# A selective scan with experts: two normalizations and part of the scan's input move from GpSimd to ScalarE

**Profile.** One profiled execution on the slowest core, in us unless ns is written; L12 is line 12 of the kernel. 1 busy time (PEld: TensorE's weight loads), 2 busy tenths in 40 slices (PEclk: granted clock), 3 DMA queues, 4 the chain that ended last, 5 costly groups with the idle time before them and its releaser, 6 DMA issues. The chain is left out here.

```text
span 1530.5 us, 19439 instructions
## 1 busy us (share of the span) xinstructions
PE 1286.7 (84%) x7072; PEld 970.4 (63%) x7072; DVE 849.1 (55%) x1193; ACT 860.2 (56%) x1446; POOL 1098.6 (72%) x650
## 2 busy tenths in 40 slices
PE   3878899879988998898899889969665599999991
PEld 1256677557666766766676666658554377777771
DVE  1256778767776777668677767858662011111113
ACT  1478778867766876676678578757631111111114
POOL 2179889899998999899999998898994222222223
PEclk9899999999989989999898999989886699999996
DMA  7101020102112010201211010121200232233317
GB/s 211 56 28 42 29 69 29 43 26 72 45 52 72 29 56 22 83 28 42 73 42 37 35 66 32 34 90 65 76 30 20 69 90 80 79 90 90 82 19 233
DMA packets 60228, 94.32 MB, mean 62 GB/s; under 512 B 8322, under 2 KB 46999, under 8 KB 60004
## 3 DMA queue, kind: packets, MB, share of 16 engines
q1 hardware_dynamic: 49860, 78.60, 15.7%
q0 software_dynamic: 10272, 14.47, 4.6%
HBM read 70.98 MB, written 27.63 MB: 64 GB/s over the span
## 5 line engine op out<-in xcount | busy, mean ns | idle before, releaser
L496 POOL TENSOR_TENSOR ch<-h,c_bc 128x1024 f32<-128x1024 f32 x256 | 607.8, 2379 | 69.0 <-DVE h L1157 65.5
L1157 DVE TENSOR_TENSOR_SCAN h<-decay,carry,banks 128x512 f32<-128x512 f32 x384 | 485.4, 1272 | 194.9 <-PE banks L875 133.4
L875 PEld LDWEIGHTS banks<-ident,uT 128*128 128x128 f32 x2048 | 259.7, 150 | 294.9 <-issue 205.1
L620 ACT ACTIVATE decay<-delta,nega 128x512 f32<-128x512 f32 x512 | 364.5, 716 | 135.8 <-DVE h L1157 134.9
L875 PE MATMUL banks<-ident,uT 128*128 128x128 f32 x2048 | 341.2, 293 | 95.4 <-POOL uT L484 43.2
L886 PE MATMUL banks<-ident,ch 128*128 128x128 f32 x2048 | 331.3, 290 | 9.6 <-POOL ch L496 6.4
L886 PEld LDWEIGHTS banks<-ident,ch 128*128 128x128 f32 x2048 | 263.1, 152 | 12.4 <-POOL ch L496 7.3
L601 POOL DMA_INDIRECT y_rows<-eo_w,gidx x40 | 61.8, 1545 | 240.5 <-DVE eo_w L1408 235.2
L1157 DVE TENSOR_TENSOR_SCAN h<-decay,banks 128x512 f32<-128x512 f32 x128 | 154.3, 1213 | 76.2 <-PE banks L875 56.2
L852 ACT ACTIVATE hid<-banks,b_sb 128x640 f32<-128x640 f32 x64 | 50.8, 793 | 244.5 <-PE banks L1131 244.5
L630 ACT ACTIVATE uT<-dxT_odd,bcT 128x512 f32<-128x512 f32 x192 | 130.1, 710 | 0.4
(11 more groups left out here) (137 smaller groups left out, 1525.8 us busy)
## 6 DMA issues: line engine op xcount, KB each, us to landing
c_bc<-c_rows SPq DMA_DIRECT2D x64, 512.0 KB, 3.7
w_even<-in_w_dram SPq DMA_DIRECT2D x8, 1024.0 KB, 8.8
w_odd<-in_w_dram SPq DMA_DIRECT2D x8, 1024.0 KB, 7.9
slot_rows<-rows POOLq DMA_DIRECT2D x1, 5160.0 KB
xg<-slot_rows SPq DMA_DIRECT2D x8, 645.0 KB, 4.3
x_in<-in_x_dram SPq DMA_DIRECT2D x8, 512.0 KB, 6.3
xb<-in_x_dram SPq DMA_DIRECT2D x8, 512.0 KB, 7.5
y_rows<-rows SPq DMA_DIRECT2D x8, 512.0 KB, 6.3
```

The source lines that it names most:

```text
L496: pool.tensor_tensor(ch[:, j % RC, :, :], h[:, k % RH:k % RH + 2, :], c_bc[:, q % RB, n % 2:n % 2 + 1, :].to_broadcast([P, 2, SEC]), ALU.m ...
L620: act.activation(decay[:, k % RD, :], delta[:, c % 2, g, :], ACT.Exp, scale=nega[:, n % NST, g:g + 1]).then_inc(decay_done, 1)
L875: mm = pe.transpose(u_ps[k % 2][:, tcol(i)], uT[:, n % 2, i, g * P:(g + 1) * P], ident[:, :])
L1157: dve.tensor_tensor_scan(h[:, k % RH, :], decay[:, k % RD, :], u_ps[k % 2], start, ALU.mult, ALU.add).then_inc(scans, 1)
```

**Timings so far.**

| | before |
|---|---|
| median of 3 runs | 1535.25 us (1529.77 to 1536.26) |
| the profiled execution, its own time | 1532.23 us |
| its span in the profile | 1530.5 us |
| TensorE matmul, busy | 1286.7 us (84%) |
| GpSimd, busy | 1098.6 us (72%) |
| ScalarE, busy | 860.2 us (56%) |
| VectorE, busy | 849.1 us (55%) |
| mean granted TensorE clock | 0.912 |

**Task.**

```python
# block 1, x: (2, 2048, 256); DI = 512 channels, 16 states
xn = (x - mu) * lax.rsqrt(var + 1e-05) * norm_w + norm_b
xi, z = split(einsum('bld,pd->blp', xn, in_proj_w))
xc = silu(causal_conv(xi, 4 taps) + conv_b)
xp = einsum('bli,pi->blp', xc, x_proj_w)
delta = softplus(xp[..., :1] * dt_w[:, 0] + dt_b)
Bp, Cp = xp[..., 1:17], xp[..., 17:]
dA = exp(delta[..., None] * -exp(A_log))
dB = delta[..., None] * Bp[:, :, None, :] * xc[..., None]
h = dA_t * h + dB_t ;  y_t = einsum('bdn,bn->bd', h, C_t)      # a scan over 2048 steps
y = (y + xc * D_skip) * silu(z)
x1 = layernorm(x + x + einsum('bli,di->bld', y, out_proj_w))
# block 2: 8 experts, top 2, 640 slots each
gates = softmax(x1 @ router_w + router_b);  dispatch the chosen rows to slots
y = sum over the chosen experts of gate * (gelu(x1 @ w1 + b1) @ w2 + b2)
out = layernorm(x1 + x1 + y)
```

**Modification.**

- Both normalizations, `(x - mean) * rstd`, go from GpSimd to ScalarE as `x * rstd + shift`. GpSimd makes `shift = -(mean * rstd)` for the four tiles of a section in two small instructions.
- The last tile of `uT` goes to ScalarE for even states. For odd states it stays on GpSimd, as a product of two tensors, one of them a column broadcast along the free axis, in place of a scaling by a number per partition.
- TensorE waits for the matching counts. In the last section some routing steps stand two steps later, and one dispatch more follows the loop.

```diff
+def by_scalar(n):
+    return QT * (n + 1) - by_pool(n)
+
+def by_pool(n):
+    return (n + 1) // 2
...
-            def normalise(s, i):
+            def front_shift(s):
                 pool.wait_ge(rstd1_done, s + 1)
-                pool.tensor_scalar(x_in[:, i, :], x_in[:, i, :], mv[:, i, 0:1], rstd[:, i:i + 1],
-                                   ALU.subtract, ALU.mult).then_inc(xn_done, 1)
+                pool.tensor_tensor(shift[:, :], mv[:, :, 0], rstd[:, :], ALU.mult).then_inc(shift1_made, 1)
+                pool.wait_ge(shift1_made, 2 * s + 1)
+                pool.tensor_scalar(shift[:, :], shift[:, :], -1.0, None, ALU.mult).then_inc(shift1_made, 1)
+
+            def back_shift(b):
+                pool.wait_ge(rstd2_done, b + 1)
+                pool.tensor_tensor(shift2[:, :], mv2[:, :, 0], rstd2[:, :], ALU.mult).then_inc(shift2_made, 1)
+                pool.wait_ge(shift2_made, 2 * b + 1)
+                pool.tensor_scalar(shift2[:, :], shift2[:, :], -1.0, None, ALU.mult).then_inc(shift2_made, 1)
...
             def make_uT(n):
...
-                if n % NST == 0:
+                if n % NST == 1:
                     wait_emptied(pool, "dxT", c, QT - 1)
                     wait_emptied(pool, "xpT", c)
                 least(pool, u_done, DG * (n - 1))
-                pool.tensor_scalar(uT[:, n % 2, QT - 1, :], dxT[c % 2][:, QT - 1, :],
-                                   bcT[:, c % 2, QT - 1, 2 + n % NST:3 + n % NST], None, ALU.mult)\
-                    .then_inc(uT_pool, 1)
+                pool.tensor_tensor(uT[:, n % 2, QT - 1, :], dxT[c % 2][:, QT - 1, :],
+                                   bcT[:, c % 2, QT - 1, 2 + n % NST:3 + n % NST].to_broadcast([P, DI]),
+                                   ALU.mult).then_inc(uT_pool, 1)
...
-            def make_x1(b, i):
-                if i == 0:
-                    pool.wait_ge(scattered, scattered_through(b - 1))
-                    least(pool, y_stored, 16 * b)
-                pool.wait_ge(rstd2_done, b + 1)
-                pool.tensor_scalar(rows[:, i, :, 0:DIM], xb[:, i:i + 1, :].to_broadcast([P, 2, DIM]),
-                                   mv2[:, i, 0:1], rstd2[:, i:i + 1], ALU.subtract, ALU.mult).then_inc(x1_done, 1)
...
-                    if k % DG == 0 and n + 1 < NST * NSEC:
+                    if k % DG == 0 and n % 2 == 0:
                         make_uT(n + 1)
...
-                        if c + 2 < NSEC and k in (22, 25, 28, 31):
-                            normalise(c + 2, (k - 22) // 3)
+                        if c + 2 < NSEC and k == 20:
+                            front_shift(c + 2)
...
-                        if b >= 0 and k in (59, 60, 61, 62):
-                            make_x1(b, k - 59)
+                        if b >= 0 and k == 58:
+                            back_shift(b)
...
-            for i in range(QT):
-                make_x1(LAST, i)
+            back_shift(LAST)
...
         @block.scalar
...
+            def normalise(s, i):
+
+                act.wait_ge(shift1_made, 2 * (s + 1))
+                act.activation(x_in[:, i, :], x_in[:, i, :], ACT.Identity, bias=shift[:, i:i + 1],
+                               scale=rstd[:, i:i + 1]).then_inc(xn_done, 1)
+
+            def make_x1(b, i):
+                if i == 0:
+                    act.wait_ge(scattered, scattered_through(b - 1))
+                    least(act, y_stored, 16 * b)
+                act.wait_ge(shift2_made, 2 * (b + 1))
+                act.activation(rows[:, i, :, 0:DIM], xb[:, i:i + 1, :].to_broadcast([P, 2, DIM]), ACT.Identity,
+                               bias=shift2[:, i:i + 1], scale=rstd2[:, i:i + 1]).then_inc(x1_done, 1)
...
+                    if n + 1 < NST * NSEC and k % DG == 2 and n % 2:
+                        make_uT(n + 1, QT - 1)
...
+                        if c + 2 < NSEC and k in (23, 25, 27, 29):
+                            normalise(c + 2, (k - 23) // 2)
...
-                        if b >= 0 and k == 57:
+                        if b >= 0 and k == 56:
                             back_rstd(b)
+                        if b >= 0 and k in (60, 61, 62, 63):
+                            make_x1(b, k - 60)
...
                 if g == 0:
-                    pe.wait_ge(uT_act, (QT - 1) * (n + 1))
-                    pe.wait_ge(uT_pool, n + 1)
+                    pe.wait_ge(uT_act, by_scalar(n))
+                    least(pe, uT_pool, by_pool(n))
```

More of the change, by code:

```diff
@@ L154, in build @@
         rstd = sb("rstd", [P, QT])
+        shift = sb("shift", [P, QT])
+        shift2 = sb("shift2", [P, QT])
         xnT = sb("xnT", [P, KD, SEC])
@@ L232, in build @@
         rstd1_done = sem("rstd1_done")
+        shift1_made = sem("shift1_made")
+        shift2_made = sem("shift2_made")
         xn_done = sem("xn_done")
@@ L535, in dispatch @@
                     rows[:, i, k, :], None, bounds_check=SLOTS - 1, oob_is_err=False).then_inc(scattered, 16)
-            for i in range(QT):
-                normalise(0, i)
+            front_shift(0)
             for g in range(DG):
                 make_dx(0, g)
-            for i in range(QT):
-                normalise(1, i)
-            make_uT(0)
+            front_shift(1)
             for c in range(NSEC):
@@ L572, in _ @@
                             dispatch(r, (k - 24) // 2)
-                        if k in (40, 41, 42, 43):
-                            make_x1(b, k - 40)
-                        if k == 51:
+                        if k == 40:
+                            back_shift(b)
+                        if k == 53:
                             gate_inputs(b)
-                        if k == 55:
+                        if k == 57:
                             gates(b)
-                        if k in range(56, 64, 2):
-                            dispatch(b, (k - 56) // 2)
-            for n in range(4, 2 * QT):
+                        if k in range(58, 64, 2):
+                            dispatch(b, (k - 58) // 2)
+            for n in range(3, 2 * QT):
                 dispatch(LAST - 1, n)
-            for i in range(QT):
-                make_x1(LAST, i)
+            back_shift(LAST)
             gate_inputs(LAST)
@@ L732, in _ @@
             front_rstd(0)
+            for i in range(QT):
+                normalise(0, i)
             take_halo(0)
@@ L762, in _ @@
                 take_dxT(0, i)
-            for i in range(QT - 1):
+            for i in range(QT):
                 make_uT(0, i)
             front_rstd(1)
+            for i in range(QT):
+                normalise(1, i)
             for c in range(NSEC):
@@ L831, in _ @@
                             back_rstd(b)
-                        if k in (46, 47):
-                            take_x1T(b, k - 46)
-                        if k == 52:
+                        if k in (42, 43, 44, 45):
+                            make_x1(b, k - 42)
+                        if k in (48, 49):
+                            take_x1T(b, k - 48)
+                        if k == 54:
                             gate_exps(b)
@@ L838, in _ @@
             back_rstd(LAST)
+            for i in range(QT):
+                make_x1(LAST, i)
             for k in range(KD):
@@ L1092, in _ @@
                             project_out(b, (k - 20) // 2, k % 2)
-                        if k in (45, 46):
-                            x1_T(b, k - 45)
-                        if k == 48:
+                        if k in (47, 48):
+                            x1_T(b, k - 47)
+                        if k == 50:
                             route(b)
-                        if k == 52:
+                        if k == 54:
                             count(b)
@@ L1349, in _ @@
                     else:
-                        if k in (16, 49):
+                        if k in (16, 51):
                             choose(r if k == 16 else b, 0)
                             choose(r if k == 16 else b, 1)
-                        if k in (17, 50):
+                        if k in (17, 52):
                             choose(r if k == 17 else b, 2)
@@ L1356, in _ @@
                             choose(r if k == 17 else b, 4)
-                        if k in (18, 51):
+                        if k in (18, 53):
                             choose(r if k == 18 else b, 5)
                             choose(r if k == 18 else b, 6)
-                        if k in (20, 53):
+                        if k in (20, 55):
                             place(r if k == 20 else b, 0)
@@ L1363, in _ @@
                             gate_sums(r if k == 20 else b, 0)
-                        if k in (21, 54):
+                        if k in (21, 56):
                             place(r if k == 21 else b, 2)
```

**Forecast.** GpSimd was taken to set the loop's pace, with TensorE close behind. From 1535 us, 75 for the loop and 7 for prologue and end were subtracted, giving 1453; the prediction was 1455 us, range 1410 to 1500.

**Effect.** New time over old: 0.9432, so faster.

| | before | after |
|---|---|---|
| median, us | 1532.51 (4 runs, 1528.2 to 1536.26) | 1445.91 (4 runs, 1441.84 to 1447.54) |
| ratio, 95% interval | | 0.9432 (0.9395 to 0.9468) |
| profiled span, us | 1530.5 | 1445.2 |
| GpSimd busy, us | 1098.6 | 870.9 |
| ScalarE busy, us | 860.2 | 929.3 |

The kernel is 5.7% faster. GpSimd lost 228 us of busy time, and the span became 85 us shorter. First the page's groups of instructions of the kernel after, which answer to the earlier trace rows; the columns are count, busy us and mean ns of one, and idle time before.

The account below looks back on a forecast made before the run.

Parts of the forecast that it names:

- GpSimd sets the pace, with TensorE close behind.: Loop over eight sections: GpSimd fullest, 136 to 142 us of each 150 us stretch; TensorE 109 to 134.
- The work removed: 216 us net.: GpSimd loses 102, 66 and 39 us of tiles and normalizations, 17 by cheaper products, gains 8; about 195 in the loop.
- the odd states' product: Odd states' input tiles on GpSimd: product of two tensors at 1.33 us against scaling at 1.60, about 17 us saved.
- The sixteen pairs of small products: Tiny products added by the change, an estimated 8 us in all.
- Not all of the 195 us comes back: 7%, 75 us.: Loop: TensorE, 89% busy in the fuller stretch, and ScalarE's crowded steps near section ends limit the gain to about 75 us.
- Some 9 us in each middle section and more in the last.: Split of the loop's gain: some 9 us per middle section, more in the last, where TensorE has less to do.
- ScalarE's 82 us.: Work added to ScalarE: 64 tiles at 0.71 us, normalizations 23 and 14 us; some 10 us per section.
- Prologue and end, 7 us.: After the loop, 8.25 us of GpSimd become about 3.5 on ScalarE; prologue saves about as little; together some 7 us.
- The rival, a late shift that holds back ScalarE's decays (1550 us).: Every section: ScalarE waits for lagging GpSimd's shifts, decays come late, a few microseconds lost; about 1550 us, chance of slower 0.04.

**Why the prediction was right.**

Forecast were 1455 us and a gain of 80; measured were 1446 us and 87. Outright: the gain comes mostly from the end of each section (its steps 56 to 6 of the next), where GpSimd's queue was full and the input tile that TensorE waits for stood behind the second normalization: those stretches gave 57 of the 68 us of the six middle sections, and TensorE's waits for that tile fell from 43.2 to 4.0 us. Most of it is from one of the four parts. With the second normalization alone moved the kernel took 1472.6 us, 58 of the 87 us; with it alone put back, 1487.7.

**"GpSimd sets the pace, with TensorE close behind."** Right as a mean, wrong as a picture of a section. Cut at the same steps, one middle section before had GpSimd busy for 35.81 of 36.00 us in its last stretch, but in the stretch with the convolution (steps 15 to 32) TensorE was busy for 31.20 of 31.20 us and GpSimd for 30.92. There the change took 6 us from GpSimd and the stretch stayed at 31.20; with two of the convolution's four taps left out it took 28.30, so TensorE did hold it. The first normalization lies in it: with that put back on GpSimd the kernel took 1443.2 us, no difference. The forecast read averages over 150 us, longer than a section of about 136, and so could not see which of the four parts mattered.

**The work removed: 216 us net.** Measured 228. The term that was mis-sized is the odd states' product, priced at 1.33 us by a product of two full tiles; with one operand a broadcast column it takes 1.08 us, 33 us saved and not 17. It hardly counted: with the scaling put back the kernel took 1448.2 us. The sixteen pairs of small products, put at 8 us, took 6.7.

**"Not all of the 195 us comes back: 7%, 75 us."** Right in kind: other engines' work is a floor. The loop gave 81 us. But no sum led to the 7%; it was a judgement, and that it came within 6 us is in part luck, the more so as the forecast could not tell a part worth 58 us from one worth nothing. The first part out of the full stretch came back nearly whole (58 of 62.5 us of GpSimd's time, kernel-wide), and the others add 28 us for 165 us. After all four the last stretch has 25.5 us of TensorE's and 23.3 us of ScalarE's work in 27.8; that these are what holds it there was not tested.

**"Some 9 us in each middle section and more in the last."** Measured 11.4 on average (4.5 in the first of them, 10.1 to 16.0 in the others) and 12.6 in the last. The last is not special in the way argued: with the second normalization alone moved it gave 8.3 of its 12.6 us. The prologue and the first section, which has no second normalization, gave 0.7 us together.

**ScalarE's 82 us.** By count times mean the three kinds cost 45.6 + 25.5 + 18.2 = 89 us, but its busy time rose by 69 only, since instructions back to back overlap. For 256 elements the estimate, 14 us for 32 tiles or 0.44 each, was low: 0.587 us. The Trainium skill, page "ScalarE: Activation LUTs", section "What ACT_TABLE_LOAD costs", prices an ACTIVATE at 186 ns plus 0.833 ns an element and about 93 ns for each operand that is a number per partition; with two of them that is an estimate of 585 ns for 256 elements and 799 for 512, and the traces agree (587 and 805).

**Prologue and end, 7 us.** Measured 4.4: 0.7 at the start and 3.7 behind the loop. The four tiles and their shift took 3.6 us in place of 8.5, but the output projection ahead of them was 0.4 us longer and all that follows them 0.8.

**The rival, a late shift that holds back ScalarE's decays (1550 us).** It did not come. ScalarE waited 12.8 us in all for the second shift, 5.8 at the longest, while the scan's idle time put down to a late decay fell from 32.4 to 21.7 us: the decays are made five steps ahead.

**What the forecast left out: the clock.** Some 12 of the 68 us in the middle sections lie in steps 32 to 56, and the length of these stretches goes with the granted clock. In the changed kernel the same work of steps 43 to 56 took 31.3 us at 0.84 and 28.9 at 1.00:

```profile
287.10:318.40 31.30, 29.77 (x158) 22.68 (x157) 26.44 (x34) 24.30 (x45) 21.03 (x12) 0.84 0.08 32
412.70:441.60 28.90, 25.75 (x158) 19.15 (x157) 26.74 (x35) 24.17 (x45) 26.69 (x17) 1.00 0.20 68
```

The kernel before ran these steps at 0.84 to 0.89 in five of six sections, the changed one at 1.00 in four of six; steps 32 to 43 took 20.1 us at 0.83 and 17.6 at 1.00. The means are of time at 2.4 GHz and at 1.2 GHz. In the first middle section the clock went the other way (1.00 before, 0.84 after, steps 43 to 56), and that section gave only 4.5 us.

What set the clock stays open. In both kernels TensorE waits behind step 32 of each of the six sections, while ScalarE works through the gating functions of `xc` and `z` and what stands behind them: 4.9 us in the first, 3.1 in the other five. Before the change the four transposes behind the wait took 1.08 or 1.09 us in all five; after it they took 1.01 and 1.09 in two and 0.63 in three, behind a wait as long:

```profile
646.90 1.09 PE L911 MATMUL banks<-ident,uT 128*128 128x128 f32 x4 [3.10 <-DVE h L1193]
773.43 0.63 PE L911 MATMUL banks<-ident,uT 128*128 128x128 f32 x4 [3.08 <-DVE h L1193]
```

So this wait alone does not decide. The long waits for the input tile in the stretch ahead are gone in the changed kernel, but that this gave the higher clock is argued, not shown: no run held the clock still, and how much of the 12 us is the clock's own stays open too.

**What to carry to other kernels.**

Cut the trace at the same steps of the program before pricing a move, in stretches shorter than the loop's period: work taken from a full engine came back almost whole only in the stretch where no other engine was full too (43 of 49 us in six such stretches here), and not at all beside a second full engine (35 us of GpSimd's work for nothing). Parts of a change overlap, so undoing them one by one (55 us) tells less than the whole is worth (87 us); try the strongest part alone as well. When the floor is two engines deep, the next gain needs both: relieving TensorE alone gave 2.9 us of a 31.2 us stretch before ScalarE was full.

**What the runs showed of the hardware.**

- On GpSimd a product with a broadcast column (128x512, f32) takes 1.08 us, a product of two full tiles 1.33, and a scaling by a number per partition 1.60; with two operations, subtract and multiply, 2.07. The Trainium skill, "GPSIMD Engine Reference", section "Engine selection", calls GpSimd's elementwise work with one input roughly line-rate and puts work with two inputs at about twice VectorE's time; here the scaling, with one tensor as input, is the slowest of the three one-operation forms, and the measurement decides.
- Taking work from TensorE can go with a lower clock later. With two taps left out, the mean granted clock of four executions was 0.924 to 0.927, against 0.938 to 0.941 in the changed kernel. Steps 32 to 43 ran at 0.83 in five of six sections, where the changed kernel has 0.82, 0.91, 0.91, 0.83, 1.00 and 1.00, and half of what the stretch ahead gave was lost again in steps 32 to 56 (17.5 us gained, 8.5 lost). With less to do TensorE reached its wait behind step 32 earlier: it stood still there for 3.7 to 6.5 us in each of the six sections (3.1 in five and 4.9 in one in the changed kernel), and the four transposes behind it took 1.09 us all six times (in the changed kernel 0.63 in three).
